# A node stage moved forward: layer 0's normalisation and projections inside the block that builds the edge steps

## The chip, the cores and the metric

The kernel runs on one NeuronCore of a Trainium2 chip. The metric is the device time of one execution in microseconds. One core has five instruction streams: TensorE (PE, its weight loads PEld), VectorE (DVE), ScalarE (ACT), GpSimd (POOL) and SyncE (SP, which here only issues DMAs). They meet only at semaphores, and at the barrier that ends each block of the program.

## What is computed

A graph network of four layers over 3125 nodes with 128 features and 50000 edges sorted by destination. Each layer is `x = x + gnn(relu(layernorm(x)))`. Only the first is touched. Cut to what matters, with `edge_index = (src, dst)`:

```
h = jnp.maximum(_layernorm(x, axis=-1), 0.0)
...
P1, P2, P3 = (P_w[:D], P_w[D:2 * D], P_w[2 * D:])
hP1 = h @ P1
hP2 = h @ P2
zP3 = z @ P3
pre_edge = hP1[dst] + hP2[src] + zP3[edge_type]
attn_e = leaky(pre_edge) @ y_w
...
hWc = h @ Wc_h
zWc = z @ Wc_z
t_e = hWc[src] + zWc[edge_type]
```

A softmax of `attn_e` over each destination's edges weighs `t_e`, which is summed per destination; a self term, the residual and `x` are added.

## The kernel before

Nodes lie in 25 windows of 128 (the last has 53), edges in 416 steps of up to 128 edges, each step inside one window. The program is a row of blocks; all engines meet at a barrier after each. Inside a block the order on each engine is the order in which the code is written, and the waits are written by hand. The blocks that matter here are these.

`load_constants` (L115) fills constants and starts the load of `x`. `build_steps` (L147) loads the edge lists (SP, L192 to L196, after DVE has cleared their tiles), normalises `x` on DVE over all windows at once (`layernorm`, L352, with one square root on ACT at L204), makes the matrices `pick` on DVE (L222 to L237, ending with the semaphore `picked`), and then PE multiplies seven lists by `pick` into the PSUM banks 0 to 6 (L304: 7 lists of 4 matmuls, each of them two passes in the trace, so 56 passes). DVE turns the banks into tables (L239 to L257). PE makes five chunks and two rows more (L309, L315), and DVE finishes with L261 to L295. `store_edge_rows` (L320) turns two tables and writes them to DRAM (SP, L345 and L347; semaphore `edge_rows_out`).

`layer0` (L1529) then opens with four blocks in a row: the weights are loaded (SP, L1561), `transpose_windows` (L431) turns the 25 windows of `h` on PE, ACT copying them out of PSUM (L450), `project` (L453) multiplies each window by 384 columns of weights on PE (L462), ACT copying each result to `proj` (L469), and a last block turns and projects the relations `z` (L1571 to L1585), writes `proj` to the DRAM tables `rel_src_table` and `rel_dst_table` (SP, L1598) and splits `dst` terms and `z_rows` into three bf16 parts on DVE (`split_three`, L472). After that block `attention_relational` (L1221) runs: POOL gathers rows of `rel_src_table` (L1240), SP loads edge rows (L1251) once `edge_rows_out` is complete and spills `h` (L1266), DVE compares the rows (L485) and clears `acc` (L1340), and per group of 4 steps PE (from L1381), ACT (L1447) and DVE (L1352, L1355) work in turns.

`norm_stats` (L370), which the later layers already use, takes BN_STATS per window for one of two parts of the windows (13 and 12), sends `rstd` to ACT for its root, and leaves the factor `rstd` and the term `shift`; ACT then makes `h` window by window with one ACTIVATE (Relu of x times `rstd` plus `shift`, L397).

## Time and profile before

| | us |
|---|---|
| median of 3 runs | 3249.38 |
| lowest, highest | 3246.7, 3252.88 |
| the profiled execution | 3249.19 |
| its span, first to last instruction | 3247.4 |

| engine | busy us | share of the span |
|---|---|---|
| PE | 2008.8 | 62% |
| DVE | 1975.7 | 61% |
| POOL | 1646.1 | 51% |
| ACT | 655.5 | 20% |

### The profile page before, as it was taken

The page shows a single profiled execution, that of the slowest core. Times are in us where ns is not written, and L with a number is a line of the kernel's source. Part 1 is how long each engine was busy: PE and PEld are TensorE (multiplying, and loading weights), DVE is VectorE, ACT ScalarE, POOL GpSimd, SP SyncE. Part 2 cuts the span into 40 slices and gives each one's busy share as a digit, 9 for nine tenths or more (in the row PEclk, how much of TensorE's full clock was granted, in tenths as well). Part 3 has the DMA queues.
Part 4 walks back from the last instruction along what each step waited for, and adds up shares of the span by engine and source line. Part 5 has one row for each costly group of instructions (what it writes and reads, how often), then busy time and mean ns, then how long its engine had stood idle before and what let it go on. Part 6 is the DMA issues. An engine that isn't in the chain of part 4 may idle for free. (4 is left out here: it accounts for less than half of the span.)

```text
span 3247.4 us, 50519 instructions
## 1 busy us (share of the span) xinstructions
PE 2008.8 (62%) x14935; PEld 1583.7 (49%) x14935; DVE 1975.7 (61%) x4753; ACT 655.5 (20%) x1569; POOL 1646.1 (51%) x1702
## 2 busy tenths in 40 slices
PE   3399898998975460837675343372556734665756
PEld 2277677676653350727564333262443323544644
DVE  5445776877777730836677514262578625677877
ACT  0211563636464110000000200000004511111002
POOL 0077555454400047777770177777730077777731
PEclk9699899999987655555555655675678855777878
DMA  1278565665523052646551144463533644655641
GB/s 35 84 216 219 165 179 160 171 176 150 157 73 117 1 151 54 193 104 191 146 154 57 46 104 110 122 167 87 136 110 133 271 131 145 191 176 173 208 156 40
DMA packets 348290, 443.06 MB, mean 136 GB/s; under 512 B 50549, under 2 KB 262628, under 8 KB 344068
## 3 DMA queue, kind: packets, MB, share of 16 engines
q1 hardware_dynamic: 281476, 274.44, 27.5%
q0 software_dynamic: 66560, 165.39, 19.9%
q8 instruction: 141, 2.31, 0.3%
q14 instruction: 113, 0.93, 0.1%
HBM read 330.24 MB, written 109.40 MB: 135 GB/s over the span
## 5 line engine op out<-in xcount | busy, mean ns | idle before, releaser
L763 POOL DMA_INDIRECT rows<-gat_table,idx_src x832 | 816.7, 982 | 466.9 <-issue 246.0
L1240 POOL DMA_INDIRECT rows<-rel_src_table,idx_src x416 | 405.7, 975 | 478.8 <-DMA stash<-rows 214.4
L713 DVE TENSOR_TENSOR acc<-acc,psum 128x136 f32 (+1 forms) x1248 | 370.4, 297 | 169.0 <-DVE acc L713 42.8
L691 PE MATMUL psum<-rows,wide_a 128*128 128x136 f32 x1664 | 363.1, 385 | 50.9 <-issue 26.6
L691 PEld LDWEIGHTS psum<-rows,wide_a 128*128 128x128 f32 x1664 | 315.4, 275 | 62.4 <-issue 35.2
L915 POOL DMA_INDIRECT x_nodes<-typed_table,idx_typed x212 | 204.0, 962 | 215.4 <-DMA h_t_spill<-h_t 151.1
L870 PE MATMUL psum<-dst_parts,onehot_t 128*128 x2496 | 253.8, 178 | 34.6 <-issue 16.4
L586 PE MATMUL psum<-ident,h_nodes 128*104 128x128 f32 (+3 forms) x80 | 20.4, 424 | 404.8 <-DVE h_nodes L844 388.9
L1330 DVE TENSOR_TENSOR acc<-acc,psum 128x344 f32 x416 | 212.0, 510 | 81.2 <-PE psum L1415 57.2
L837 DVE TENSOR_TENSOR h_nodes<-rows,psum 128x128 f32<-128x128 f32 (+4 forms) x16 | 7.8, 520 | 409.7 <-DMA rows<-gat_table,idx_src 409.7
L870 PEld LDWEIGHTS psum<-dst_parts,onehot_t 128*128 128x128 bf16 x2496 | 213.0, 104 | 89.4 <-issue 42.7
L1413 PE MATMUL psum<-loaded,wide_a 128*128 128x144 f32 x832 | 204.0, 339 | 70.7 <-DVE acc L1330 38.4
L691 PE MATMUL psum<-values,wide_a 128*128 128x144 f32 x832 | 165.6, 349 | 109.4 <-DVE values L700 71.2
L915 POOL DMA_INDIRECT h_t<-typed_table,idx_typed x204 | 198.1, 971 | 66.1 <-issue 61.1
L994 PE MATMUL psum<-dst_part,onehot_t 128*128 x1248 | 158.7, 257 | 102.4 <-DVE wide_a L946 84.8
L586 PEld LDWEIGHTS psum<-ident,h_nodes 128*104 128x104 f32 (+3 forms) x80 | 12.8, 180 | 409.4 <-DVE h_nodes L844 391.3
L1413 PEld LDWEIGHTS psum<-loaded,wide_a 128*128 128x128 f32 x832 | 132.4, 200 | 140.9 <-DVE acc L1330 80.6
L691 PEld LDWEIGHTS psum<-values,wide_a 128*128 128x128 f32 x832 | 136.4, 227 | 131.5 <-issue 124.3
L994 PEld LDWEIGHTS psum<-dst_part,onehot_t 128*128 128x128 bf16 x1248 | 122.9, 110 | 134.5 <-issue 110.1
L673 ACT ACTIVATE factor_exp<-factor_arg 4x1 f32<-4x1 f32 (+1 forms) x12 | 2.4, 202 | 865.2 <-DVE factor_arg L630 865.2
L1385 PE MATMUL psum<-rel_hot_t,z_part 100*128 100x512 bf16 x624 | 162.5, 399 | 0.0
L1398 PE MATMUL psum<-z_part,rel_hot_t 100*128 100x128 bf16 x2496 | 157.9, 220 | 0.0
(401 smaller groups left out, 3732.3 us busy)
## 6 DMA issues: line engine op xcount, KB each, us to landing
wide_a<-hot_rows SPq DMA_DIRECT2D x208, 256.0 KB
stash<-rows SPq DMA_DIRECT2D x104, 256.0 KB
loaded<-stash SPq DMA_DIRECT2D x104, 256.0 KB
hot_rows<-wide_a SPq DMA_DIRECT2D x104, 256.0 KB
onehot_t<-hot_t_rows SPq DMA_DIRECT2D x208, 128.0 KB
typed_table<-ring SPq DMA_DIRECT2D x25, 1024.0 KB, 3.9
edge_row<-dst_rows SPq DMA_DIRECT2D x104, 128.0 KB
edge_row<-relation_rows SPq DMA_DIRECT2D x104, 128.0 KB
```

Of the source, the lines that this page charges most:

```text
L586: last = nc.tensor.transpose(turned_bank(f, h, n), f.logits[:, h, 0:n], c.ident[:])
L691: last = nc.tensor.matmul(f.stages[n % len(f.stages)][:, (u % 2) * f.width:(u % 2 + 1) * f.width], f.onehot[:, q % HOT_RING, u, :], f.valu ...
L713: nc.vector.tensor_tensor(c.acc[:, windows[u], :], c.acc[:, windows[u], :], f.stages[n % len(f.stages)][:, (u % 2) * f.width:(u % 2 + 1) * ...
L763: nc.gpsimd.indirect_dma_start(out=rows[:, q % GAT_RING, u, 0:GAT_ROW], out_offset=None, in_=table[:, :], in_offset=bass.IndirectOffsetOnA ...
L870: last = nc.tensor.matmul(dst_banks[k % 2][:, at:at + H4], in_bank(f.onehot_t[:, q % ROW_RING], u, P), parts[:, windows[u], part * H4:(par ...
L915: nc.gpsimd.indirect_dma_start(out=landing[q % LANDING][:, u, :], out_offset=None, in_=table[:, :], in_offset=bass.IndirectOffsetOnAxis(ap ...
L994: last = nc.tensor.matmul(in_bank(query_banks[q % 2], u, D), in_bank(f.onehot_t[:, q % ROW_RING], u, P), parts[part][:, windows[u], :], st ...
L1240: nc.gpsimd.indirect_dma_start(out=f.rows[:, r, u, :], out_offset=None, in_=table[:, :], in_offset=bass.IndirectOffsetOnAxis(ap=c.idx_src[ ...
L1330: nc.vector.tensor_tensor(c.acc[:, windows[u], :], c.acc[:, windows[u], :], f.stages[n % len(f.stages)][:, 0:REL_WIDTH], ALU.add).then_inc ...
L1385: nc.tensor.matmul(pre, z_parts[part][:, b, 0:D], f.rel_hot_t[:, r, b], start=False, stop=False, skip_group_check=True)
L1398: last = nc.tensor.matmul(in_bank(f.value, u, D), in_bank(f.rel_hot_t[:, r, b], u, P), z_parts[part][:, b, D:2 * D], start=b + part == 0, ...
L1413: nc.tensor.matmul(stage[:, 0:D + 2 * H8], f.onehot[:, q % HOT_RING, u, :], f.loaded[:, q % REL_LOADS, u, :], start=True, stop=True)
```

## The change

The node stage of layer 0 (normalisation, transposes, projections, the relations' projection, the tables' writes, the splits) leaves its four blocks, which are gone, and stands in `build_steps`. The layer normalisation takes the form of `norm_stats` in two parts, with ACT scaling window by window. The 25 windows go in groups of four: PE turns a group (banks 6 and 7), ACT copies it to `h_t`, PE projects it into banks 0 to 5 in turn. ACT copies the projections of windows 0 to 11 out, DVE those of windows 12 to 24, after it has made `pick`. PE's matmuls of the edge lists stand behind the last projection, and each waits until its bank is free (`FREED`). DVE splits behind its copies and ahead of `window` (L239 of before). SP issues the seven weight loads ahead of the edge loads, and both table writes at the end. `z_rows`, `y_w` and the parts are allocated around both stages. Cut to its core:

```diff
+FREED = tuple(max(w + 1 - 12 for w in range(12, WINDOWS) if w % 6 == k) for k in range(6))
...
+        h_t = sb("h_t", [D, N_PAD])
+        w_node = sb("w_node", [D, 3, D])
+        w_rel = sb("w_rel", [D, 2, D])
+        z = sb("z", [RELS // 2, 2, D])
+        z_t = sb("z_t", [D, RELS])
+        proj = sb("proj", [P, WINDOWS, 3 * D])
+        norm = norm_state(nc, c, st)
...
+        turn_banks, proj_banks, act_rows = c.banks[6:8], c.banks[0:6], 12
         @block.sync
         def _(sp):
+            for to, source in ((w_node[:, 0], a["L0_gnn_P_w"][D:2 * D, :]), (w_node[:, 1], a["L0_gnn_Wc_w"][0:D, :]),
+                               (w_node[:, 2], a["L0_gnn_P_w"][0:D, :]), (w_rel[:, 0], a["L0_gnn_P_w"][2 * D:3 * D, :]),
+                               (w_rel[:, 1], a["L0_gnn_Wc_w"][D:2 * D, :]), (c.y_w[:], a["L0_gnn_y_w"]),
+                               (z[:], a["L0_gnn_z"].rearrange("(b r) d -> r b d", b=2))):
+                sp.dma_start(to, source).then_inc(weights_in, 16)
             sp.wait_ge(cleared, 6)
             n = 0
             for k in range(6):
...
                 sp.dma_start(to[LAST_ROWS:LAST_ROWS + 1, IC - 1, 0:TAIL - off],
                              source[off + FULL_TILES * P:N_EDGES].rearrange("(p e) -> p e", p=1)).then_inc(loaded, 16)
                 n += 3
+            sp.wait_ge(weights_in, 16 * 7)
             sp.wait_ge(loaded, 16 * n)
+            sp.wait_ge(rows_act, act_rows)
+            sp.wait_ge(rows_dve, WINDOWS - act_rows)
+            for table, lo, hi in ((c.rel_src_table, 0, 2 * D), (c.rel_dst_table, 2 * D, 3 * D)):
+                sp.dma_start(table.rearrange("(w n) d -> n w d", n=P), proj[:, :, lo:hi]).then_inc(tables_out, 16)
+            sp.wait_ge(tables_out, 32)
         @block.scalar
         def _(act):
-            act.wait_ge(c.stats_ready, 1)
-            nc.scalar.activation(c.rstd[:], c.rstd[:], ACT.Sqrt).then_inc(c.root_ready, 1)
+            def root(part):
+                w0, w1 = NORM_PARTS[part]
+                act.wait_ge(norm.stats_ready, part + 1)
+                nc.scalar.activation(c.rstd[:, w0:w1], c.rstd[:, w0:w1], ACT.Sqrt).then_inc(norm.root_ready, 1)
+            def scale(w):
+                act.wait_ge(norm.shift_ready, 1 if w < NORM_PARTS[0][1] else 2)
+                nc.scalar.activation(c.h[:, w, :], c.x[:, w, :], ACT.Relu, bias=norm.shift[:, w:w + 1],
+                                     scale=c.rstd[:, w:w + 1]).then_inc(norm.h_ready, 1)
+            def copy_h(g):
+                w0, w1 = groups[g]
+                act.wait_ge(turned, g + 1)
+                nc.scalar.copy(h_t[:, w0 * P:w1 * P], turn_banks[g % 2][:, 0:(w1 - w0) * P]).then_inc(h_t_ready, 1)
+            def copy_rows(g):
+                for w in range(*groups[g]):
+                    act.wait_ge(projected, w + 1)
+                    nc.scalar.copy(proj[:, w, :], proj_banks[w % 6][:, 0:3 * D]).then_inc(rows_act, 1)
+            root(0)
+            for g, (w0, w1) in enumerate(groups):
+                if g == 2:
+                    root(1)
+                for w in range(w0, w1):
+                    scale(w)
+                if g == 0:
+                    act.wait_ge(z_turned, 1)
+                    nc.scalar.copy(z_t[:], c.banks[0][:, 0:RELS]).then_inc(z_t_ready, 1)
+                if g:
+                    copy_h(g - 1)
+                if g == 1:
+                    act.wait_ge(z_projected, 1)
+                    for b in range(2):
+                        nc.scalar.copy(c.z_rows[:, b, 0:2 * D], c.banks[4 + b][0:100, 0:2 * D]).then_inc(z_rows_ready, 1)
+                if 2 <= g < 2 + act_rows // 4:
+                    copy_rows(g - 2)
+            copy_h(len(groups) - 1)
...
             dve.wait_ge(c.x_loaded, 32)
-            layernorm(nc, c, chain)
+            for part in range(len(NORM_PARTS)):
+                norm_stats(nc, c, norm, dve, chain, part)
             dve.wait_ge(loaded, 16 * 18)
...
             nc.vector.tensor_tensor(nat[:, 1], nat[:, 0], nat[:, 1], ALU.not_equal).then_inc(picked, 1)
+            for w in range(act_rows, WINDOWS):
+                dve.wait_ge(projected, w + 1)
+                nc.vector.tensor_copy(proj[:, w, :], proj_banks[w % 6][:, 0:3 * D]).then_inc(rows_dve, 1)
+            dve.wait_ge(rows_act, act_rows)
+            dve.wait_ge(rows_dve, WINDOWS - act_rows)
+            split_three(nc, chain, proj[:, :, 2 * D:3 * D], [p[:] for p in c.dst_parts], c.wide_a[:])
+            dve.wait_ge(z_rows_ready, 2)
+            split_three(nc, chain, c.z_rows[:], [p[:] for p in c.z_parts],
+                        c.wide_a[0:HALF_RELS, 0:4, :].rearrange("p (b k) d -> p b (k d)", b=2))
             dve.wait_ge(by_step, 7)
...
         @block.tensor
         def _(pe):
+            def turn(g):
+                w0, w1 = groups[g]
+                pe.wait_ge(norm.h_ready, w1)
+                if g >= 2:
+                    pe.wait_ge(h_t_ready, g - 1)
+                for w in range(w0, w1):
+                    last = nc.tensor.transpose(in_bank(turn_banks[g % 2], w - w0, P), c.h[:, w, :], c.ident[:])
+                last.then_inc(turned, 1)
+            pe.wait_ge(weights_in, 16 * 7)
+            for b in range(2):
+                last = nc.tensor.transpose(c.banks[0][:, b * 100:(b + 1) * 100], z[:, b, :], c.ident[0:100, 0:100])
+            last.then_inc(z_turned, 1)
+            turn(0)
+            pe.wait_ge(z_t_ready, 1)
+            for b in range(2):
+                last = nc.tensor.matmul(c.banks[4 + b][0:100, 0:2 * D], z_t[:, b * 100:(b + 1) * 100],
+                                        w_rel[:].rearrange("p k d -> p (k d)"), start=True, stop=True)
+            last.then_inc(z_projected, 1)
+            for g, (w0, w1) in enumerate(groups):
+                if g + 1 < len(groups):
+                    turn(g + 1)
+                pe.wait_ge(h_t_ready, g + 1)
+                if g == 1:
+                    pe.wait_ge(z_rows_ready, 2)
+                for w in range(w0, w1):
+                    if w >= 6 and w - 6 < act_rows:
+                        pe.wait_ge(rows_act, w - 5)
+                    elif w >= 6:
+                        pe.wait_ge(rows_dve, w - 5 - act_rows)
+                    nc.tensor.matmul(proj_banks[w % 6][:, 0:3 * D], h_t[:, w * P:(w + 1) * P],
+                                     w_node[:].rearrange("p k d -> p (k d)"), start=True, stop=True).then_inc(projected, 1)
             pe.wait_ge(picked, 1)
+            pe.wait_ge(rows_act, act_rows)
             for k in range(7):
+                if k < 6:
+                    pe.wait_ge(rows_dve, FREED[k])
+                else:
+                    pe.wait_ge(h_t_ready, len(groups))
                 for i in range(IC):
...
-        z_rows = sb("z_rows", [HALF_RELS, 2, 2 * D])
-        y_w = sb("y_w", [D, H8])
...
-                transpose_windows(nc, c, c.h, c.h_t)
-                project(nc, c, w_node[:].rearrange("p k d -> p (k d)"), 3 * D, proj)
...
-                    def _(dve):
-                        chain = Chain(dve, vec_done)
-                        split_three(nc, chain, proj[:, :, 2 * D:3 * D], [p[:] for p in parts], c.wide_a[:])
-                        dve.wait_ge(z_rows_ready, 2)
-                        split_three(nc, chain, z_rows[:], [p[:] for p in z_parts],
...
-            attention_relational(nc, c, c.rel_src_table, z_parts, parts, y_w[:])
+        z_rows, y_w = c.z_rows, c.y_w
+        attention_relational(nc, c, c.rel_src_table, c.z_parts, c.dst_parts, c.y_w[:])
...
-        build_steps(nc, c, a)
-        store_edge_rows(nc, c)
...
-        layer0(nc, c, a)
+        with ExitStack() as rel:
+            def sbr(name, shape, dt=F32):
+                return rel.enter_context(nc.sbuf_tensor(unique(c, name), shape, dt))
+            c.z_rows, c.y_w = sbr("z_rows", [HALF_RELS, 2, 2 * D]), sbr("y_w", [D, H8])
+            c.dst_parts = [sbr(f"dst_part{k}", [P, WINDOWS, D], BF16) for k in range(3)]
+            c.z_parts = [sbr(f"z_part{k}", [HALF_RELS, 2, 2 * D], BF16) for k in range(3)]
+            build_steps(nc, c, a)
+            store_edge_rows(nc, c)
+            layer0(nc, c, a)
```

On PE, in the block of the steps, before (from the block's first row):

```order
L298 UNCONDITIONAL_BRANCH
L304 MATMUL psum<-pick,nat 128x416 x24
L304 MATMUL psum<-pick,tile_row 128x416 x4
L309 MATMUL psum<-nat,pick 104x128 x8
L309 MATMUL psum<-nat,pick 96x128 x4
L309 MATMUL psum<-nat,pick 72x128 x4
L309 MATMUL psum<-nat,pick 40x128 x4
L315 MATMUL psum<-pick,ends 128x416 x8
```

and now, from the turning of group 5 on (L384 turns, L408 projects, L419 is L304 of before, L424 is L309):

```order
L384 MATMUL psum<-ident,h_nodes 128x128 x4
L408 MATMUL psum<-w_node,h_t 128x384 x4
L384 MATMUL psum<-ident,h_nodes 128x128
L408 MATMUL psum<-w_node,h_t 128x384 x5
L419 MATMUL psum<-pick,nat 128x416 x24
L419 MATMUL psum<-pick,tile_row 128x416 x4
L424 MATMUL psum<-nat,pick 104x128 x8
```

All 25 turns and 25 projections moved ahead of the edge lists' matmuls.

On DVE, between the last work on `pick` and the first table, before:

```order
L237 TENSOR_TENSOR nat<-nat 98x512
L239 TENSOR_TENSOR window<-iota,psum 128x416
L240 TENSOR_SCALAR window<-window 128x416
L241 CAST window_i<-window 1x416
L242 SCALAR_TENSOR_TENSOR dst_local<-window,psum 128x416
```

and now (L309 copies windows out of PSUM, L589 to L593 split):

```order
L309 COPY proj<-psum 128x384 x13
L589 CAST dst_part_39<-proj 128x3200
L590 TENSOR_TENSOR wide_a<-proj,dst_part_39 128x3200
L591 CAST dst_part_40<-wide_a 128x3200
L592 TENSOR_TENSOR wide_a<-wide_a,dst_part_40 128x3200
L593 CAST dst_part_41<-wide_a 128x3200
L589 CAST z_part_42<-z_rows 100x512
L590 TENSOR_TENSOR wide_a<-z_rows,z_part_42 100x512
L591 CAST z_part_43<-wide_a 100x512
L592 TENSOR_TENSOR wide_a<-wide_a,z_part_43 100x512
L593 CAST z_part_44<-wide_a 100x512
L317 TENSOR_TENSOR window<-iota,psum 128x416
```

Thirteen copies and both splits now stand where DVE had nothing.

On SP, after the edge rows are stored, before:

```order
L347 DMA relation_rows<-row_pad 8x128
L325 UNCONDITIONAL_BRANCH
L1555 UNCONDITIONAL_BRANCH
L1561 DMA w_node<-in_L_gnn_P_w 128x128
L1561 DMA w_node<-in_L_gnn_Wc_w 128x128
```

and now:

```order
L462 DMA relation_rows<-row_pad 8x128
L440 UNCONDITIONAL_BRANCH
L1359 UNCONDITIONAL_BRANCH
L1366 DMA edge_row<-dst_rows 128x512
L1366 DMA edge_row<-relation_rows 128x512
```

The attention's block, which reads the stored rows, follows their store at once.

## Rows read from the trace of the kernel before

**Rows 1.** Windows: busy time, clock and DMA of two stretches
```profile
core 0: us, PE busy (x) PEld busy (x) DVE busy (x) ACT busy (x) POOL busy (x), PEclk, DMA share, GB/s
49.00:65.40 16.40, 16.36 (x47) 8.56 (x45) 0.00 (x0) 0.00 (x0) 0.00 (x0) 1.00 0.00 0
...
109.80:156.30 46.50, 23.17 (x81) 15.35 (x81) 16.79 (x10) 16.61 (x35) 0.00 (x0) 0.76 0.38 116
```

**Rows 2.** Timeline of SP's issues: start us, us, engine, line, operation
```profile
108.96 0.40 SPq L347 DMA_DIRECT2D relation_rows<-row_pad  x1
109.84 0.37 SPq L1561 DMA_DIRECT2D w_node<-in_L_gnn_P_w  x1
...
156.36 0.33 SPq L1251 DMA_DIRECT2D edge_row<-dst_rows  x1
...
159.11 0.43 SPq L1266 DMA_DIRECT2D x_spill<-h_nodes  x1
```

**Rows 3.** Timeline of PE, up to 165 us
```profile
42.60 19.97 PE L304 MATMUL psum<-pick,nat 98*128 98x416 f32 x48 [42.60 <-DVE nat L237]
...
115.27 5.34 PE L442 MATMUL psum<-ident,h_nodes 128*128 128x128 f32 x25 [8.22 <-PEq L1554]
121.60 16.36 PE L462 MATMUL psum<-w_node,h_t 128*128 128x384 f32 x50 [0.99 <-PEq L434]
```

**Rows 4.** Timeline of DVE, the block of the steps
```profile
13.26 3.49 DVE L355 TENSOR_REDUCE mean<-x_nodes 128x25 f32<-128x3200 f32 x1 [0.66 <-DMA x_nodes<-in_x]
...
33.78 1.50 DVE L222 CAST nat<-nat_i 98x2560 f32<-98x2560 int32 x1
...
41.85 0.69 DVE L237 TENSOR_TENSOR nat<-nat 98x512 f32<-98x512 f32 x1
...
65.40 0.59 DVE L239 TENSOR_TENSOR window<-iota,psum 128x416 f32<-128x416 f32 x1 [22.86 <-PE psum L304]
```

**Rows 5.** Timeline of DVE, the splits and the attention's start
```profile
138.79 3.49 DVE L474 CAST dst_part<-proj 128x3200 bf16<-128x3200 f32 x1 [31.01 <-PEq L455]
...
155.46 0.43 DVE L478 CAST z_part<-wide_a 100x512 bf16<-100x512 f32 x1
159.84 0.35 DVE L485 TENSOR_SCALAR onehot_t<-edge_row,down 128x512 bf16<-128x512 bf16 x1 [3.95 <-DMA edge_row<-relation_rows]
...
162.59 7.22 DVE L1340 MEMSET acc<- 128x8600 f32 x1 [1.74 <-issue]
...
174.94 0.69 DVE L1352 TENSOR_TENSOR leaky<-leaky,psum 128x512 f32<-128x512 f32 x1 [4.08 <-ACT leaky L1447]
...
179.89 0.69 DVE L1352 TENSOR_TENSOR leaky<-leaky,psum 128x512 f32<-128x512 f32 x1 [2.27 <-ACT leaky L1447]
```

**Rows 6.** Groups by line, 0 to 157 us: busy us, mean ns, idle before
```profile
L469 ACT COPY proj<-psum 128x384 f32<-128x384 f32 x25 | 12.0, 478 | 5.2 <-PE psum L462 5.2
...
L450 ACT COPY h_t<-psum 128x512 f32<-128x512 f32 (+1 forms) x7 | 3.7, 540 | 89.6 <-PE psum L442 89.5
```

**Rows 7.** Timeline of the second layer's node stage, the same form as the new code
```profile
1138.25 2.61 DVE L374 BATCH_NORM_STATS2 norm_stats<-x_nodes 128x6 f32<-128x128 f32 x13 [1.90 <-PEq L91]
...
1142.60 5.11 ACT L397 ACTIVATE h_nodes<-x_nodes,norm_shift,rstd 128x128 f32<-128x128 f32 x13 [0.52 <-DVE norm_shift L387]
...
1143.63 2.40 DVE L374 BATCH_NORM_STATS2 norm_stats<-x_nodes 128x6 f32<-128x128 f32 x12
```

**Rows 8.** Timeline of the attention's start: last gather of group 0, first matmuls
```profile
161.04 0.94 POOL L1240 DMA_INDIRECT rows<-rel_src_table,idx_src  x1 [0.30 <-issue]
...
169.28 1.09 PE L1381 MATMUL psum<-ident,rows 128*128 128x128 f32 x4 [28.60 <-DMA rows<-rel_src_table,idx_src]
```

**Rows 9.** Windows, as in rows 1: clock beside PE's load in two later stretches
```profile
952.00:968.00 16.00, 10.79 (x55) 6.07 (x56) 13.89 (x29) 14.79 (x36) 0.00 (x0) 1.00 0.33 95
1174.00:1218.00 44.00, 35.62 (x268) 27.78 (x267) 7.35 (x20) 0.00 (x0) 33.26 (x35) 0.50 0.78 203
```

**Rows 10.** DMA issues of the whole trace: KB each, median us to landing
```profile
rel_dst_table<-proj SPq DMA_DIRECT2D x1, 1600.0 KB, 16.2
...
gat_table<-gat_rows SPq DMA_DIRECT2D x2, 66.0 KB, 3.0
```

64 lines of the change are left out of this document (12 added, 52 removed).

## The prediction

> **What bounds the kernel now.** I read the windows first, to see which engine works in which stretch, then the timelines of SP, PE and DVE over the first 175 us, then the groups by line for the price of one operation. The question for each stretch is which engine the others wait for.
>
> The first 175 us are a chain of stages with one busy engine each. DVE normalises and makes `pick` until 42.5 while PE has done nothing [rows 3, 4]. Then PE works alone: DVE waits 22.86 us for the edge lists [rows 4]. After the edge rows are stored comes the node stage. SP's issues date its bounds: the first weight load at 109.84 and the attention's first load at 156.36, 46.5 us apart [rows 2]. In those 46.5 us PE is busy 23.2, DVE 16.8, ACT 16.6 and POOL not at all [rows 1]: three engines work one after another, and the DVE splits (138.79 to 155.89) close it [rows 5]. Nothing in the stage needs the edge tables, and the edge lists need nothing of it, so the two can share the time in which one engine waited.
>
> **What goes.** From 109.84 to 156.36 everything leaves: 46.5 us, with its four barriers [rows 2]. What was in it must fit elsewhere. There are two covers: PE's idle time before 42.6, and DVE's 22.86 us of waiting behind it.
>
> **The normalisation.** Before, DVE takes from 13.26 to 33.78, 20.5 us, and is done with `pick` at 42.5 [rows 4]. The second layer already runs the new form: from the first BN_STATS (1138.25) to the first ACTIVATE (1142.60) 4.35 us [rows 7]. So the first window of `h` is started at 13.26 + 4.35 = 17.6. The second part costs DVE about the same, but its root stands on ACT behind eight scalings, three copies of the relations and one of `h_t`; I put it at 23.5, so `pick` is made by 23.5 + 8.8 = 32.3 instead of 42.5. It is not what the edge lists will wait for any more. The seven weight loads (424 KB) are issued while SP waits for DVE's clearing, so the edge loads aren't later. The two tables, 4.8 MB, landed within 16.2 us [rows 10], about 300 GB/s, so at worst 424 KB hold up `x` by 1.4 us; I take 0, as they are queued behind it, and keep 1.4 for the range.
>
> **The projections, on ACT and PE.** ACT is the slower of the two. Up to the scaling of window 23 it has 24 scalings of 5.11 / 13 = 0.393 us, 9.4 [rows 7]; 12 copies of 384 columns at 0.48, 5.7, and 4 copies to `h_t` at 0.54, 2.2 [rows 6]; four small ones, some 1.3. That is 18.6, and I add 3 for its waits, most of all for the relations' projection and the first windows, which PE takes at the lower clock. So 17.6 + 21.6 = 39.2. Behind it PE still has five turns and nine windows. A turn costs 5.34 / 25 = 0.21 at the lower clock, so 0.5 for five at the higher; a window 16.36 / 25 = 0.65, 5.9 for nine [rows 3]. With 0.4 for handovers that is 46.0, and DVE's copy of the last window (0.59 for a row like it [rows 4], and 0.3 for its semaphores) ends at 46.9.
>
> **The edge lists.** They start at 46.9 instead of 42.6, but on an engine that has just been working. Before, the 56 passes took 65.40 - 42.60 = 22.8 us [rows 3, 4]; from 49.0 on 47 of them took 16.36, 0.348 each [rows 1], so the first nine took 0.71 each, twice that, as at the lower level. At 0.348 all 56 take 19.5: DVE's `window` can start at 46.9 + 19.5 + 0.2 = 66.6, which is 1.2 later than before. Had they to start low again, it would be 3.3 more.
>
> **What is hidden.** DVE's splits take 155.89 - 138.79 = 17.1 us [rows 5] from 46.9 to 64.0, inside PE's 56 passes, 2.6 before their end. Both hang on the last copy, so this cover doesn't shrink if the projections are late; if the splits were dearer by more than 2.6 us, `window` would wait for them. The table writes (17 us) end near 64, over 40 us before their block ends. The rest of the block and the store of the edge rows are the same instructions, 1.2 later; the attention's block begins at 109.84 + 1.2 = 111.0.
>
> **The added wait.** The store of the edge rows used to have 47 us before its readers. Now the attention's SP waits for it. The nearest row of a small write to DRAM is 66 KB in 3.0 us [rows 10]; the last store would be issued at 108.96 + 1.2 = 110.2 [rows 2] and land at 113.2, so the edge loads and the spill of `h` queued behind them go 2.2 late. POOL's gathers don't wait. The first leaky (L1352) came 18.6 us after the block's first load, behind gathers that landed 12.9 after it, 7.3 after the issue of the group's last [rows 5, 8]. The other path is DVE's: load 113.2, compare 3.5 later, 1.1 for three compares, up to 1.7 idle, 7.2 of clearing, 1.1 for the next compares: 127.8, under 111.0 + 18.6 = 129.6. So the wait costs nothing as long as the gathers keep their time; if the whole start moves with the load it costs 2.2, if the gathers land sooner, since the spill is now behind them, up to 1.8 are gained.
>
> The Trainium skill (DMA: Bandwidth & Descriptors, "Anatomy of one DMA") puts the fixed part of a DMA at about 2.0 us, mostly the receipt of the write. By it the small store would be an estimated 1.0 us earlier than by the row, and the slow end of the sum 1.0 us lower; the value taken is the same.
>
> **The sum.** 46.5 gone, 1.2 added, 0 at the attention's start: 45.3 us. From there on all instructions are the same and each group follows 4.95 us after the one before [rows 5], so it should reach the end whole. The profiled execution's 3249.19 (span 3247.4, 1.8 around it) less 45.3 is 3203.9. The median, 3249.38, is 0.2 above it.
>
> **Rivals.** *Low clock in the node stage, 3222 us.* TensorE may stay at 1.2 GHz, for it works in pieces between ACT's. For it: 44 us at 81% busy with a granted clock of 0.50. Against it: 16 us at 67% busy with 1.00 [rows 9]. And at the lower level PE has 4 x 1.31 + 0.86 = 6.1 us of work per group against ACT's 4 x 0.393 + 0.54 + 4 x 0.48 = 4.0, so it would have no gaps, which is how it rose at 49.0. Price: 25 windows at 1.31, 25 turns at 0.21 and some 2 for the relations are 40.3 from 19.2 on, 59.5; with the last copy 60.4, and the lists in 22.8: 83.4, 18.0 late. The saving is 28.5 less what the start gives: 3221, and 3222 with `x` a little late.
> The Trainium skill (TensorE: Matmul & The Clock Gate, "HAM oscillation") says that idle gaps between bursts of matmuls put the array back to the half rate, which speaks for this rival; the two rows above disagree on it, so I leave it small.
>
> *ACT and PE take turns, 3219 us.* If the order of waits lets neither run ahead, PE's 3.1 us per group add to ACT's 4.0 in five groups: 15.5 more. Against: the turn of a group is written a group ahead and six banks take the windows.
>
> *Slower than before, 3370 us.* The same low clock, but kept: all 56 passes at 0.71 (17.0 more than in the rival above, 35.0 in all) and the two ends at twice 5 us, 40 in all; then the attention's groups, at most doubled from 4.95. It decides from the second such group on (46.5 - 40 = 6.5 us); over a first chunk of 26 groups it would be up to 129 us more, 3249 + 123 = 3372, say 3370. Against: before, the first groups ran right after an idle PE just the same.
>
> *The change doesn't do what it says.* The order on the engines shows the turns and projections ahead of the lists and nothing between the store and the attention, so I give it no chance of its own.
>
> **Chances.** Forecast 0.86, low clock 0.07, turns 0.05, slower 0.01, and 0.01 for no change from a cause not seen. Range of the forecast: the bounds are -1.2 (lists on time) and -1.8 (gathers sooner) on one side, +1.4 (`x`), +2.2 (store), +3.3 (lists start low) on the other; the runs of before spread by 3 us to either side. 3204 less 3 less 3 is 3198; 3204 plus 6.9 plus 3 is 3214, and I take 3197 to 3214. The two rivals near 3220 stay out. A difference under 0.2% (6.5 us) can't be told from none here: faster 0.98, same 0.01, slower 0.01.
>
> **What would show it.** In the profile after: the first ACTIVATE of `h` at 17.6; the last projection near 46 and the lists from 47 at 0.35 a pass; `window` at 66.6, with splits done before; no engine-wide gap after the store, the attention's first load between 111 and 113.5, the first leaky near 129.6. The clock windows from 20 to 47 decide on the first rival. The prediction is wrong if the lists start after 52, if the splits end after them, or if the attention's start takes over 21 us.

## The result, and the profile after

The changed kernel takes 3196.2 us (median of four runs, 3192.7 to 3199.9) beside 3248.4 of the kernel before (3246.7 to 3252.9): ratio 0.984, 95% interval 0.982 to 0.985. That is faster, as forecast, and 0.8 us below the range. The two profiled executions differ by 49.3 us (span 3198.1 against 3247.4), where the sum of the prediction said 45.3. Two more sets of runs of the unedited changed kernel follow below.

Timeline of ACT, from the first root to its last scaling (start us, us, engine, line, operation; in brackets the idle time before and what ended it):

```profile
17.43 0.21 ACT L238 ACTIVATE rstd<-rstd 128x13 f32<-128x13 f32 x1 [6.99 <-DVE rstd L499]
18.16 1.65 ACT L242 ACTIVATE h_nodes<-x_nodes,norm_shift,rstd 128x128 f32<-128x128 f32 x4 [0.52 <-DVE norm_shift L502]
...
22.71 0.65 ACT L269 COPY z_rows<-psum 100x256 f32<-100x256 f32 x2 [0.68 <-PE psum L394]
...
25.37 1.62 ACT L253 COPY proj<-psum 128x384 f32<-128x384 f32 x4
26.85 1.67 ACT L242 ACTIVATE h_nodes<-x_nodes,norm_shift,rstd 128x128 f32<-128x128 f32 x4
28.40 0.60 ACT L248 COPY h_t<-psum 128x512 f32<-128x512 f32 x1
28.87 1.66 ACT L253 COPY proj<-psum 128x384 f32<-128x384 f32 x4
...
35.86 0.58 ACT L242 ACTIVATE h_nodes<-x_nodes,norm_shift,rstd 128x128 f32<-128x128 f32 x1
```

From 18.16 to 35.86 ACT waits once, 0.68 us, for the relations. Four copies of 384 columns follow each other within 26.85 - 25.37 = 1.48 us, 0.37 each, though each lasts longer: in a row they overlap. The last window's scaling starts at 35.86.

Timeline of PE in the same stretch:

```profile
19.86 1.11 PE L384 MATMUL psum<-ident,h_nodes 128*128 128x128 f32 x4 [3.74 <-ACT h_nodes L242]
20.76 1.91 PE L394 MATMUL psum<-w_rel,z_t 128*100 128x256 f32 x4
22.47 0.73 PE L384 MATMUL psum<-ident,h_nodes 128*128 128x128 f32 x4
23.04 2.75 PE L408 MATMUL psum<-w_node,h_t 128*128 128x384 f32 x8
...
35.63 0.66 PE L384 MATMUL psum<-ident,h_nodes 128*128 128x128 f32 x4 [0.20 <-ACT h_nodes L242]
36.13 2.83 PE L408 MATMUL psum<-w_node,h_t 128*128 128x384 f32 x8
38.80 0.27 PE L384 MATMUL psum<-ident,h_nodes 128*128 128x128 f32 x1
38.90 3.39 PE L408 MATMUL psum<-w_node,h_t 128*128 128x384 f32 x10
43.04 1.28 PE L419 MATMUL psum<-pick,nat 98*128 98x416 f32 x3 [0.74 <-DVE proj L309]
```

The first four turns take 0.90 us up to the next instruction, 0.22 each, as at the lower level of the clock in [rows 3] (0.21), and later ones 0.11. From 23.04 on a pass of 384 columns starts 0.32 after the one before, as in [rows 3], where a window of two passes takes 0.65. After 23.04 PE waits for ACT twice, 0.2 us each: the two are nearly in balance. The edge lists start at 43.04. The 0.74 us before them is a wait for DVE's copy of the last window: window 24 lies in bank 0, and the list made first goes into bank 0. The wait stands in every trace of the new order; to begin with the list of another bank was not tried.

Timeline of DVE; the rows at 31.93 and 62.94 answer to L237 and L239 in [rows 4], the last four to [rows 5]:

```profile
13.81 2.61 DVE L489 BATCH_NORM_STATS2 norm_stats<-x_nodes 128x6 f32<-128x128 f32 x13 [0.80 <-DMA x_nodes<-in_x]
...
31.93 0.69 DVE L306 TENSOR_TENSOR nat<-nat 98x512 f32<-98x512 f32 x1
...
39.75 3.14 DVE L309 COPY proj<-psum 128x384 f32<-128x384 f32 x5 [0.20 <-PE psum L408]
43.00 3.48 DVE L589 CAST dst_part<-proj 128x3200 bf16<-128x3200 f32 x1
...
62.94 0.59 DVE L317 TENSOR_TENSOR window<-iota,psum 128x416 f32<-128x416 f32 x1 [2.84 <-PE psum L419]
...
84.87 0.60 DVE L339 MEMSET border<- 128x645 f32 x1 [13.86 <-PE psum L430]
...
112.81 0.55 DVE L600 TENSOR_SCALAR onehot_t<-edge_row,down 128x512 bf16<-128x512 bf16 x1 [7.25 <-DMA edge_row<-relation_rows]
115.63 7.22 DVE L1455 MEMSET acc<- 128x8600 f32 x1 [1.74 <-issue]
125.52 0.69 DVE L1467 TENSOR_TENSOR leaky<-leaky,psum 128x512 f32<-128x512 f32 x1 [1.64 <-ACT leaky L1562]
...
135.38 0.69 DVE L1467 TENSOR_TENSOR leaky<-leaky,psum 128x512 f32<-128x512 f32 x1 [2.74 <-ACT leaky L1562]
```

Of DVE's 22.86 us of waiting in [rows 4] 2.84 are left, behind the splits. The first leaky comes 49.4 us earlier than in [rows 5].

SP's issues at the seam of store and attention, which answer to [rows 2]:

```profile
106.75 0.39 SPq L462 DMA_DIRECT2D relation_rows<-row_pad  x1
108.58 0.35 SPq L1366 DMA_DIRECT2D edge_row<-dst_rows  x1
...
111.35 0.43 SPq L1381 DMA_DIRECT2D x_spill<-h_nodes  x1
```

The added wait is there. Between the last store and the first load lie 1.83 us, where in [rows 2] the barrier alone took 0.88 up to the next issue.

Windows, which answer to [rows 1]:

```profile
core 0: us, PE busy (x) PEld busy (x) DVE busy (x) ACT busy (x) POOL busy (x), PEclk, DMA share, GB/s
...
23.00:43.00 20.00, 18.88 (x69) 10.82 (x67) 15.75 (x33) 14.19 (x38) 0.00 (x0) 1.00 0.00 0
43.00:62.90 19.90, 19.79 (x56) 10.56 (x56) 16.79 (x10) 0.00 (x0) 0.00 (x0) 1.00 0.78 248
```

Three engines work at once from 23 to 43, and from 43 to 62.9 PE, DVE and the table writes (248 GB/s). The granted clock reads 1.00 here, but it reads 1.00 from 19.86 to 23.04 as well, where PE's turns take twice as long, and in the kernel before from 42.6 to 49.0, where the passes take 0.71 for 0.348. So early in the program the level is read from the length of the passes, here and below, and not from `PEclk`.

### The profile page after: what moved, and what is told of

Same layout as the page of the kernel before. It is cut to its first block and busy times, and to the rows that moved or that the text cites. A ratio compares the mean times of both kernels' runs of the same rounds, so it can differ in the third digit from the quotient of the medians.

```text
span 3198.1 us, 50547 instructions
## 1 busy us (share of the span) xinstructions
PE 2003.4 (63%) x14935; PEld 1576.7 (49%) x14935; DVE 1971.3 (62%) x4800; ACT 657.7 (21%) x1582; POOL 1641.9 (51%) x1702
## 5 line engine op out<-in xcount | busy, mean ns | idle before, releaser
L1543 ACT ACTIVATE rel_hot<-iota,relation 128x200 bf16<-128x200 f32 x416 | 157.4, 450 | 0.0
```

Source lines behind the costliest of these rows:

```text
L1543: last = nc.scalar.activation(f.rel_hot[:, q % REL_HOTS, u, :], c.iota[:, 0:RELS], ACT.Abs, scale=-1.0, bias=c.relation[:, s:s + 1])
```

## The experiments

All kernels run beside the kernel before on the same chip. The time from a first leaky to the end differs from one execution to the next by some microseconds, with the same instructions, so small effects are read from the trace. The marks are: start of the edge lists (PE), DVE's first table (`window`), its first operation on the borders, PE's first matmul in the attention, and DVE's third leaky, after which all traces have the same pitch of 4.93.

| kernel | lists | `window` | borders | PE in attention | third leaky | us | ratio |
|---|---|---|---|---|---|---|---|
| before | 42.6 | 65.4 | 87.1 | 169.3 | 184.8 | 3248.4 | 1 |
| changed | 43.0 | 62.9 | 84.9 | 119.9 | 135.4 | 3196.2 | 0.984 |
| e0_after, the same | 42.8 | 62.7 | 84.8 | 120.2 | 135.7 | 3199.7 | 0.986 |
| e13_after, the same | 43.6 | 63.5 | 84.8 | 120.0 | 135.3 | 3204.4 | 0.986 |
| e1_lists_first | 32.5 | 54.3 | 102.9 | 137.8 | 153.1 | 3218.0 | 0.992 |
| e3_split_twice | 43.6 | 75.0 | 95.8 | 131.1 | 146.1 | 3208.3 | 0.989 |
| e4_before_warm | 42.9 | 62.8 | 83.8 | 165.4 | 180.9 | 3245.8 | 0.9995 |
| e5_old_norm | 56.8 | 76.7 | 97.6 | 133.0 | 148.0 | 3207.9 | 0.989 |
| e7_rows8 | 43.7 | 63.6 | 85.2 | 120.4 | 135.8 | 3192.3 (one run) | |
| e8_store_folded | 43.2 | 63.1 | 85.4 | 115.6 | 130.5 | 3196.8 | 0.986 |
| e9_chunks_early | 43.0 | 62.9 | 73.2 | 108.3 | 123.2 | 3185.8 | 0.982 |
| e6_spill_early | 42.6 | 62.5 | 83.3 | 114.5 | 134.9 | 3200.3 | 0.985 |
| e12_best | 43.2 | 63.1 | 73.5 | 100.3 | 116.0 | 3183.6 | 0.980 |
| e14_all | 43.5 | 63.4 | 73.8 | 100.5 | 116.4 | 3189.9 | 0.982 |
| e15_best2 | 41.8 | 61.7 | 72.1 | 98.8 | 114.6 | 3180.4 | 0.980 |
| e16_rows_twice | 47.7 | 67.6 | 88.6 | 123.8 | 139.0 | 3198.6 (one run) | |

Times of one row may be held against its own kernel before only (3244.2 to 3248.6 in the five sets), so the ratio is the better column; its 95% interval is 0.0010 to 0.0025 to either side.

**The changed kernel again**, twice.

> The changed kernel again, unedited. Question: how much of the measured 52.2 us between the medians is the change, and how much is the spread of single executions. Theory A (the profiled executions tell it: spans 3247.4 and 3198.1): the pairs differ by 49.3 us, so this kernel takes about 3199 to 3200 against 3249. Theory B (something outside the profiled execution gains 3 us more): the pairs differ by 52 us. The edge lists start at 43.0 us in both.

> The changed kernel once more, unedited, beside the versions above, so that they are compared on the same chip in the same hour. Expected: first leaky at 125.5 to 125.9 as in its two traces so far, 49 us before that of the kernel before; time 0.984 to 0.986 of the kernel before.

0.9855 [0.9835, 0.9875] and 0.9859 [0.9842, 0.9876]: 48.1 and 44.3 us between the medians, after 52.2 in the first set. Over the three sets that is 48, and the traces' third leaky says 49.4, 49.1 and 49.5. The change is worth some 48 to 49 us; the first set's time was some 3 us lower than that, and the repeats, with the same instructions, don't show it again, so theory B of the first run has nothing for it.

**The order.** PE's and DVE's node work behind the lists:

```
+            pe.wait_ge(picked, 1)
+            for k in range(7):
...
+                last.then_inc(by_step, 1)
+            pe.wait_ge(taken, 1)
             pe.wait_ge(weights_in, 16 * 7)
...
-            pe.wait_ge(picked, 1)
             pe.wait_ge(rows_act, act_rows)
-            for k in range(7):
...
-            pe.wait_ge(taken, 1)
+            pe.wait_ge(rows_dve, WINDOWS - act_rows)
```

> Same block, but TensorE makes the edge lists first and turns and projects the nodes only after the lists are taken; the nodes' copies and splits on DVE stand behind the lists' reading as well. Question: what is the order worth, beyond having everything in one block. Theory A (the projections ahead fill a time in which TensorE had nothing, and the splits one in which DVE waited): the lists start at 32.6 on an engine that has been idle, take 22.8 as before and are taken near 64; then TensorE's 22 us of node work, the last splits 17 us behind it, and the rest of DVE's work (17.5 us after its wait) end the block near 122, 20 us later than the changed kernel: 3219 us. Theory B (the gain is that barriers and idle starts fell away, the order is indifferent): under 5 us slower, 3204 us or less.

The third leaky is 17.7 late and the time 18.3 more than the first of the repeats on the same chip: theory A, a little under its 20, mainly because the lists are taken at 62.4 and not near 64. The chunks' passes end at 96.1 here, under DVE's splits (to 102.7), so DVE's wait of 13.9 us for them is gone; 18 is what the order is worth net of that. The other 32 of the change's 49 us are one block for five, with the new normalisation. That last alone brings the lists' start from 42.6 to 32.5 in this run; the rest was not taken apart further.

**The cover of the splits.** The destination rows are split twice.

```
+            split_three(nc, chain, proj[:, :, 2 * D:3 * D], [p[:] for p in c.dst_parts], c.wide_a[:])
             split_three(nc, chain, proj[:, :, 2 * D:3 * D], [p[:] for p in c.dst_parts], c.wide_a[:])
```

> The changed kernel with the split of the destination rows done twice (same values written again), which adds about 17 us of DVE work behind the last copy. Question: how thin is the cover of the splits. Theory A: DVE was idle 2.84 us before the window's first operation, so that operation comes at 62.94 + 17.0 - 2.84 = 77.1, 14.2 us later, and the kernel is 14 us slower (3214). Theory B (the wait for the chunks behind it, 13.9 us of idle DVE, absorbs it): that wait hangs on the lists' reading and cannot absorb it; if it did, the kernel would be within 2 us of the changed one.

Timeline of DVE in this run, the start of each of the two splits:

```profile
43.57 3.49 DVE L590 CAST dst_part<-proj 128x3200 bf16<-128x3200 f32 x1
...
57.86 3.48 DVE L590 CAST dst_part<-proj 128x3200 bf16<-128x3200 f32 x1
```

`window` comes at 75.0, 12.1 late, not 14.2: one such split is 14.3 us (57.86 less 43.57), since the relations' 2.8 weren't doubled, which the expectation had missed. 14.3 - 2.84 = 11.5, and 0.6 of a later start of the lists: theory A, and the cover is 2.84 us thin. At the third leaky 10.7 are left, since the chunks' 40 passes took 6.60 here and 7.75 in the changed kernel; the time, 8.6 us over the first repeat, agrees within its interval.

**The clock alone.** The kernel before, with PE kept busy ahead of the lists.

```
+            pe.wait_ge(c.root_ready, 1)
+            for _k in range(15):
+                nc.tensor.matmul(c.banks[7][:, 0:STEPS], c.ident[:], c.iota[:, 0:STEPS], start=True, stop=True)
             pe.wait_ge(picked, 1)
```

> The kernel before, with 15 extra matmuls of 416 columns on TensorE (their result is not used) between the root of the normalisation (28.0 us) and the making of pick (42.6 us), where TensorE had nothing to do. Question: how much of the gain at the lists is only that TensorE has been working before them. Theory A (the lists' first nine passes ran at the lower clock because the engine came out of idleness): the 56 passes take 19.5 to 19.9 instead of 22.8 and the kernel is 3 us faster than the kernel before, about 3246. Theory B (the lists are slower there for another reason, DVE or DMA beside them): no difference, 3249.

From the start of the lists to `window` 19.9 us instead of 22.8, as after the change: theory A. The first nine passes have lost their double length. The third leaky is 3.9 earlier; the time, at 0.9995 [0.9984, 1.0005], can't show a gain of this size.

**The normalisation.**

```
-            for part in range(len(NORM_PARTS)):
-                norm_stats(nc, c, norm, dve, chain, part)
+            layernorm(nc, c, chain)
+            for w in range(WINDOWS):
+                dve.sem_inc(norm.h_ready, 1)
```

> The changed kernel with the normalisation as before: DVE makes mean, variance and the scaled h for all windows at once, ACT only takes the root. Everything else of the new block stays. Question: how much of the gain hangs on moving the scalings to ACT. Theory A (TensorE's turns and projections, 19.3 us from the first window, start when h is there): h is there at 13.8 + 20.5 = 34.3 instead of 18.2; three us of relations at the start and 19.3 of projections end near 57, the lists start at 57.6 instead of 43.0, and the kernel takes 14.6 us more than the changed one, 3214. Theory B (ACT's work is what sets the lists' start; it loses 9.4 us of scalings here and has only 6.3 of copies): the projections run through faster than 19.3 and the lists start near 51.

PE's first turn is at 34.6, the lists at 56.80: 13.8 late, theory A. PE never waits for ACT's row copies here, and from its first turn to the lists are 22.2 us. In the changed kernel it is 23.2. So PE's own chain is 22.2, and ACT adds 1.0. The third leaky is 12.6 later, and the time is 36 us below that of the kernel before, where the changed kernel saves some 48: the other form of the normalisation is worth some 12 us of the change.

**Who sets the lists' start.** Four runs.

> The changed kernel with ACT copying 8 windows' projections instead of 12, DVE the other 17. Question: does ACT or TensorE set when the edge lists start. Theory A (what the prediction went by: ACT is the slower of the two): ACT has 4 x 0.37 = 1.5 us less, the lists start at 41.5 instead of 43.0. Theory B (from 23.04 on TensorE has 19.3 us of its own and waited only 0.4 for ACT): the lists start at 42.6 to 43.0.

ACT was 0.4 earlier with window 24 in spite of a later start, and the lists began no earlier: 43.66. But this run can't decide what holds in the changed kernel's first trace, since its own first eight passes of projection took 4.05 us instead of 2.75, at half speed for longer. Behind them PE never waits for ACT: here PE's chain sets the start. The repeats differ in the same way (2.75 and 3.88).

```
+                    nc.scalar.copy(again, proj_banks[w % 6][:, 0:3 * D])
                     nc.scalar.copy(proj[:, w, :], proj_banks[w % 6][:, 0:3 * D]).then_inc(rows_act, 1)
```

> The changed kernel with each of ACT's 12 copies of 384 columns done twice, once into memory that nobody reads. Question: what does such a copy cost on ACT when it stands in a row, and does ACT then set the lists' start. Theory A (a copy costs 0.37, the distance from one to the next in the trace of the changed kernel): ACT is 12 x 0.37 = 4.4 later, has scaled window 24 near 40.3 instead of 35.9, and the lists start near 47.4 instead of 43.0. Theory B (it costs 0.48, the busy time of one, as in the prediction): 5.8 later, window 24 near 41.7 and the lists near 48.8. Theory C (TensorE had the whole of its time covered): under 2 us later.

Timeline of ACT in this run, a few of the 24 copies and the last window:

```profile
25.43 0.48 ACT L255 COPY wide_a<-psum 128x384 f32<-128x384 f32 x1
25.80 0.49 ACT L256 COPY proj<-psum 128x384 f32<-128x384 f32 x1
26.18 0.50 ACT L255 COPY wide_a<-psum 128x384 f32<-128x384 f32 x1
...
37.98 0.70 ACT L256 COPY proj<-psum 128x384 f32<-128x384 f32 x1
...
40.36 0.71 ACT L243 ACTIVATE h_nodes<-x_nodes,norm_shift,rstd 128x128 f32<-128x128 f32 x1
```

Each copy lasts 0.48 or more and the next starts 0.37 after it. Window 24 is 4.50 later (35.86 to 40.36), which is 12 times 0.37, and the lists 4.62: theory A. PE now waits for ACT twice for 1.72 us, so the long start of PE in this run (3.81 for its first eight passes) is covered. Where ACT has more to do than PE it sets the start, and its price is the distance of the starts.

The chain started earlier, on top of the edits below:

```
+            act.wait_ge(z_turned, 1)
+            nc.scalar.copy(z_t[:], c.banks[0][:, 0:RELS]).then_inc(z_t_ready, 1)
             root(0)
...
             last.then_inc(z_turned, 1)
-            turn(0)
             pe.wait_ge(z_t_ready, 1)
...
             last.then_inc(z_projected, 1)
+            turn(0)
...
-NORM_PARTS = ((0, 13), (13, WINDOWS))
+NORM_PARTS = ((0, 8), (8, WINDOWS))
```

> The three edits of the run above, and two at the start of the block: the relations are turned and projected before the first windows of h (TensorE and ACT wait there anyway), and the first part of the statistics is 8 windows instead of 13 (this also goes for the second layer). Question: does the lists' start follow the start of TensorE's chain. Theory A (TensorE's own 22.2 us from its first turn set it, and about 1 us of waiting for ACT): the first scaling comes at 17.1 instead of 18.2, and without the relations' matmuls behind it TensorE projects from 20.8 instead of 23.0; the lists start at 41.0 instead of 43.0, the first leaky 2.0 before that of the run above; 3179 us. Theory B (ACT now sets it all, its work being unchanged in sum): the lists start no earlier than 42.3.

It failed: first scaling at 18.1, lists at 43.5, and 0.982 where the version without it has 0.980. Timeline of ACT:

```profile
8.35 1.28 ACT L265 ACT_TABLE_LOAD   x1 [8.35 <-PEq L118]
15.77 0.33 ACT L265 COPY z_t<-psum 128x200 f32<-128x200 f32 x1 [6.13 <-PE psum L404]
16.11 1.28 ACT L247 ACT_TABLE_LOAD   x1
17.40 0.21 ACT L247 ACTIVATE rstd<-rstd 128x8 f32<-128x8 f32 x1
18.09 3.19 ACT L251 ACTIVATE h_nodes<-x_nodes,norm_shift,rstd 128x128 f32<-128x128 f32 x8 [0.47 <-DVE norm_shift L524]
```

There are two table loads where the changed kernel has one, at 9.16, ahead of the root. With a plain copy in front, the copy got a load (L265, 8.35, while ACT was idle) and the root got another behind it (L247, 16.11), on the path. The lists lost more than that: the first eight passes of projection took 4.73 us here, against 2.75 in the changed kernel, and why is not shown: the repeats of the changed kernel differ in it too. And the second layer, which shares the parts, lost 3.1 us: from its first statistics to the first projection at full rate 23.1 instead of 20.1. Mended (the root ahead of the copy, own parts for the first layer):

> The version with early chunks, folded store and early spill, and the start of the block mended: the first root stands ahead of the relations' copy on ACT again, so that its table load (1.28 us) lies in ACT's idle time as in the changed kernel and not behind the copy, and the split of the statistics into 8 and 17 windows is for the first layer alone. Question: does the lists' start follow the start of TensorE's chain, once nothing new stands ahead of it. Theory A (TensorE's chain sets it): first scaling near 16.9 instead of 18.2, first projections from 20.7; lists at 41.2 or, if more of the first group runs at the lower clock, up to 42.6; 3181 us, 1 to 3 less than the version without these two edits. Theory B (ACT sets it; its work is the same in sum but starts 1.3 earlier): lists at 41.8 whatever the clock of the first group.

First scaling 17.05, window 24 at 34.63, lists at 41.78: each 1.1 to 1.3 earlier, as theory B has it. The lists' start alone would fit theory A's range as well; what decides is that PE waits for ACT:

```profile
34.38 0.66 PE L399 MATMUL psum<-ident,h_nodes 128*128 128x128 f32 x4 [0.20 <-ACT h_nodes L251]
```

The table load is back in the idle time, at 9.21, and there is one. So ACT's row of work sets the lists' start as long as PE comes early to its full speed; where it comes late (3.9 to 4.1 us for the first eight passes, in three traces), PE's does, at 43.6 to 43.7. In time this version (0.980) and the one without the earlier start (0.980) can't be told apart.

**The store.** Turned and copied while DVE works on the borders, stored at the end of the block, no block of its own:

```
             last.then_inc(by_chunk, 1)
+            pe.wait_ge(taken, 1)
+            for b, source in enumerate((c.dst_local, c.relation)):
+                for k in range(NCH):
+                    last = nc.tensor.transpose(c.banks[4 + b][0:CH, k * P:(k + 1) * P], source[:, k * CH:(k + 1) * CH], c.ident[:])
+                last.then_inc(rows_turned, 1)
...
-            store_edge_rows(nc, c)
```

> The changed kernel with the edge rows turned, copied (on ACT) and stored inside the block that makes them, in the time in which DVE goes on with the borders; the block of the store is gone. Question: what do that block and the wait for its store cost at the attention's start. Theory A (block of 4.7 us from 102.7 to 107.4 and 1.2 us of waiting for the store are on the path; the gathers set the start): POOL's first gather comes 4.8 earlier, the attention's first load 5.9 earlier, and the first leaky of DVE at 120.8 instead of 125.5, since it hangs on the gathers; 3195 us. Theory B (the load's wait sets it, not the gathers): the first leaky comes 5.9 earlier, 119.6.

First leaky 120.66, within 0.2 of theory A, but partly by luck: DVE came to the borders 0.5 later here than in the changed kernel's trace. Counted from there, the first gather and PE's first matmul come 4.8 and 4.7 earlier, the first load 5.7, and the leaky 5.4. PE follows the gathers to 0.1; the leaky's other 0.6 is that PE took 5.0 us from its first matmul to it, and 5.7 in the changed kernel. So the attention's start hangs on the gathers in the main, as the prediction had it. The time doesn't show the gain: the ratio is 0.986 as without the edit, with 0.0025 to either side.

**The spill.**

```
+            sp.wait_ge(norm.h_ready, WINDOWS)
+            sp.dma_start(c.x_spill, c.h[:].rearrange("p w d -> p (w d)")).then_inc(c.h_spilled, 16)
...
-            sp.dma_start(c.x_spill, h_flat).then_inc(f.spilled, 16)
```

> The changed kernel with the spill of h (1.6 MB) issued inside the tables' block as soon as h is scaled (near 36) and not in the attention's block among the first gathers. Question: are the first gathers, on which the attention's start hangs (TensorE's first matmul comes 11.5 us after POOL's first gather), held up by the spill. Theory A (the 16 queues carry the spill's 1.6 MB, 5.3 us in the second such spill's row, in front of part of the gathers): TensorE's first matmul and DVE's first leaky come 1 to 2 us earlier, 124 instead of 125.5. Theory B (the gathers take what their own descriptors take): no change within 0.4 us. In either case the time changes by less than a few runs can tell; the trace decides.

POOL's first gather and the last of the first group in the changed kernel, then the first gather in this run:

```profile
108.39 1.11 POOL L1355 DMA_INDIRECT rows<-rel_src_table,idx_src  x1 [99.09 <-POOLq L440]
...
112.31 0.94 POOL L1355 DMA_INDIRECT rows<-rel_src_table,idx_src  x1 [0.30 <-issue]
```

```profile
106.81 1.11 POOL L1357 DMA_INDIRECT rows<-rel_src_table,idx_src  x1 [98.06 <-POOLq L442]
```

Theory A has the cause, but not the sizes. PE's first matmul comes 7.7 after POOL's first gather instead of 11.5: the spill had cost the gathers 3.8. The whole block begins 1.6 earlier here (106.81 for 108.39), so of the first leaky's 3.6 us (121.95 for 125.52) 2.0 are the edit's. And yet the third leaky is only 0.5 earlier. Timelines of PE and DVE:

```profile
114.51 1.09 PE L1497 MATMUL psum<-ident,rows 128*128 128x128 f32 x4 [11.26 <-DMA rows<-rel_src_table,idx_src]
...
122.68 1.88 PE L1519 MATMUL psum<-y_w,leaky 128*128 128x8 f32 x8 [2.09 <-DVE leaky L1468]
...
124.41 1.09 PE L1497 MATMUL psum<-ident,rows 128*128 128x128 f32 x4
...
125.30 2.77 PE L1501 MATMUL psum<-rel_hot_t,z_part 100*128 100x512 bf16 x6
```

```profile
113.78 7.22 DVE L1456 MEMSET acc<- 128x8600 f32 x1 [1.74 <-issue]
...
121.95 0.68 DVE L1468 TENSOR_TENSOR leaky<-leaky,psum 128x512 f32<-128x512 f32 x1
...
129.98 0.69 DVE L1468 TENSOR_TENSOR leaky<-leaky,psum 128x512 f32<-128x512 f32 x1 [5.97 <-ACT leaky L1563]
```

DVE's clearing is now what the first leaky waits for, and it takes 1.8 of the 3.8. PE waits 2.1 for that leaky. Its granted clock had risen to 1.00 (from 120 to 122) and is 0.50 again from 124 to 128, so the second group runs at the lower level (1.09 and 2.77, against 0.64 and 1.46 at the higher): 8.0 to the next leaky instead of 4.93, which takes the other 2.0 and 1.1 more. That the wait brought the clock down is a reading of this one trace; in the changed kernel's three, PE has no such wait there and its second group runs at the higher level. The costs that took the place of the one removed stood right behind it.

**A version that beats both.** The chunks' lists need only `pick` and the loaded edges, so they can follow the edge lists in banks that are free (7) or freed one by one (6, 0, 1):

```
-            pe.wait_ge(taken, 1)
             for k, (s0, n) in enumerate(CHUNKS):
+                if k == 4:
+                    pe.wait_ge(freed, 1)
...
+                pe.wait_ge(freed, 2 + k)
```

> The changed kernel with the per-chunk lists and the two lists of ends made right behind the edge lists, in banks that are free or freed one by one (a semaphore after DVE's first, fourth and ninth reading), instead of after DVE has taken all lists. Question: what is DVE's wait of 13.86 us for them (71.0 to 84.87) made of. Theory A (8.3 us in which TensorE waits for DVE, then 3 us for coming back from idleness, the passes themselves run beside DVE): 40 passes take 4.7 and 16 take 5.9 from 62.8 on, DVE's border clearing starts near 73.6 instead of 84.9 and the kernel is 11.3 us faster than the changed one, 3188. Theory B (the passes only move and DVE waits all the same, for instance because its reading of a bank slows): under 8 us faster.

```profile
62.58 4.66 PE L429 MATMUL psum<-nat,pick 98*104 98x128 f32 x40
67.16 5.86 PE L436 MATMUL psum<-pick,ends 98*128 98x416 f32 x16
```

The 40 passes take 4.66 instead of 7.75 and nobody waits ahead of them; DVE's wait of 13.86 is 1.95, the third leaky 12.2 earlier, and the ratio 0.982 beside 0.986. Theory A.

> Three edits together on the changed kernel: the chunks' lists right behind the edge lists (12.2 us at the first leaky, run alone), the store of the edge rows folded into the block (4.9, run alone), the spill early (0 to 2). Question: do they add up, or does one take the other's cover. Theory A (they lie one behind the other on the path): first leaky at 125.5 - 12.2 - 4.9 = 108.4, less what the spill gives; 3181 us. Theory B (the fold had TensorE's turns and ACT's copies in DVE's wait of 13.9 us, which the early chunks take away, so the store ends late and the first load waits): the first load of edge rows waits for the store and the first leaky comes no earlier than 110.

Theory A: the third leaky is 19.4 earlier. That is 12.2 and 4.9 as alone, and 2.3 that are left for the spill, which pays here: the clearing starts nearer to the gathers (5.7 us after the first, 7.0 in the run alone), PE doesn't wait for the first leaky, and its second group runs at the higher clock. With the earlier chain (e15_best2) it is 20.8 us, and the kernel takes 3180.4 us, 0.980 [0.979, 0.981] of the kernel before, beside 0.984 to 0.986 of the changed one.

## Why the prediction was right, and where it was off

Right in direction and mechanism; the size of the sum was 4 us too small, nearly all of it in one term, and the first median lies 0.8 us below the range.

- **What goes**, 46.5: as read. Nothing is left between store and attention but the wait.
- **The normalisation**: first scaling at 17.6 predicted, 18.16 found, `pick` made at 32.6 instead of 32.3. `x` landed 0.55 later. That is inside the 1.4 kept for the weight loads, but 0.4 of it lay in the issue of `x` itself, 3.52 us instead of 3.12, before the first weight load; that issue took 2.7 to 3.8 us in the other runs. The edge loads were issued 0.65 later and not as early as before, since SP was still issuing weights; nobody waited for them. The new normalisation was put as no more than a condition, and the run with the old form shows its worth: 13.8 us at the lists.
- **The projections, on ACT and PE**: this is the step that failed, by 3.9 (lists at 43.04 and not at 46.9). The largest part is "I add 3 for its waits": ACT waited 0.7, so 2.3 too much. It was an allowance, not read from a row; in the repeat in which PE was slow to start ACT's waits and stretched copies came to 0.8 us more, still far from 3. The second part is "12 copies of 384 columns at 0.48, 5.7, and 4 copies to `h_t` at 0.54, 2.2". That took the mean of [rows 6], where nearly every copy stands alone between two waits. In a row they cost 0.37 and 0.47, 1.6 us less in all, and the four small ones were 0.9 for 1.3. With the first scaling 0.6 late that makes 3.8 at ACT's last full group (35.40 for 39.2). The run with the copies doubled shows the price of a copy. The tail from ACT's last full group to the lists was right: 7.7 predicted, 7.6 found.
- **The edge lists**: 19.5 and 0.2 predicted, 19.9 found, and the kernel before does the same once PE is busy ahead of them. So `window` came 2.5 earlier than before, not 1.2 later.
- **What is hidden**: splits 2.84 ahead of the passes' end (2.6 predicted), shown by the doubled split to be all the cover there is. The tables landed by 59.9, 48 us before the first gather.
- **The added wait**: it is 1.0 and not 2.2, the last store and the first load being 1.83 apart where the barrier took 0.88. It is hidden behind the gathers, as said. And "if the gathers land sooner" was the case in part: from the last gather of the first group (112.31) to PE 7.55 instead of the 8.24 of [rows 8], 0.7 of the 1.8 kept for it. The runs with the spill moved show that it is the spill that the gathers feel. The last store was issued at 106.75 and had landed by 108.58, 1.8 us, where the sum had 3.0 from a row of 66 KB. The Trainium skill (DMA: Bandwidth & Descriptors, "Anatomy of one DMA") gives its fixed part of about 2.0 us for DMAs issued by GpSimd; this store is issued by SP, and 1.8 is near that figure without testing it.
- **The sum** by the trace: 3.7 at `window`, 0.7 at the attention, less 0.3 in the chunks' passes, are the 4.1 between 45.3 and the 49.4 of the first leaky.
- **Low clock in the node stage**, the first rival: PE ran at half speed, as at the lower level (1.2 GHz), for its first 3 us and then at the higher one to 62.9, with projections 0.65 apart. The gaps of 0.2 and 0.7 us in between brought no fall. The case of the Trainium skill (TensorE: Matmul & The Clock Gate, "HAM oscillation") is one of waits for DMA longer than the bursts between them, so these short gaps don't speak against it; the prediction had left the length of the gaps out. Why the stretch of 44 us in [rows 9] stays at 0.50 no run here shows. **Take turns**: PE ran one group ahead and waited 0.4 in all. **Slower**: nothing of it.
- **The range**: it was missed by less than the 3 us by which executions differ. Its fast end let `window` come 1.2 sooner than forecast, that is at the time of before; it came 3.7 sooner. With that bound the range would have reached to 3194.5. Of the three medians of the changed kernel two lie inside the range as it stood.

## To carry to other kernels

The mean duration of an operation is its price only where it stands alone. In a row, the price is the distance between two starts, and a row of the same operations elsewhere in the trace shows it. A wait that one engine has for another is worth looking into even where the change doesn't touch it: the largest gain here, 12 us for a moved loop, lay in a gap of 13.9 us that stood in the trace of before all along, as 13.6. And before a cost is taken away, see what stands right behind it: the spill was 3.8 us for the gathers, DVE's clearing took half of it, and a group of PE at the lower clock took the rest, until other edits moved both.

## What was new about the hardware

- ACT's copies out of PSUM overlap: 0.48 to 0.70 long, 0.37 apart, in three rows of eight with scalings between. Their shown length grows as long as ACT doesn't wait.
- How many passes PE runs at half speed after idleness differs between executions of one program: the first eight passes of projection took 2.75, 2.75 and 3.88 us in three, and up to 4.73 in near relatives. That moved the lists by 0.6 to 0.8 us. The granted clock of the profile doesn't show it there: it reads 1.00 from the start of the program on.
- In one trace PE's clock fell from 1.00 to 0.50 after a wait of 2.1 us that came 6 us after it had begun to work (the run with the spill alone moved); waits of 0.2 to 0.7 us, after longer work, brought no fall. The 40 passes of the chunks, after some 8 us without work, took 6.6 to 8.1 us, and 4.66 right behind other work.
- A plain copy ahead of ACT's first root cost a second table load of 1.28 us: one ahead of the copy, at 8.35, and one ahead of the root, at 16.11, on the path. With the root first there is one load, and the copies behind it need none.
- A spill of 1.6 MB issued among POOL's gathers delays them by 3.8 us.
